# Turning the inner direction of a sort's DVE operations in a graph network kernel

**Profile.** One profiled execution on the slowest core, in us unless ns is written; L12 is line 12 of the kernel. 1 busy time (PEld: TensorE's weight loads), 2 busy tenths in 40 slices (PEclk: granted clock), 3 DMA queues, 4 the chain that ended last, 5 costly groups with the idle time before them and its releaser, 6 DMA issues.

```text
span 2625.1 us, 76025 instructions
## 1 busy us (share of the span) xinstructions
PE 2085.2 (79%) x17354; PEld 1779.2 (68%) x17354; DVE 1663.1 (63%) x5331; ACT 1099.1 (42%) x4051; POOL 1692.2 (64%) x1616
## 2 busy tenths in 40 slices
PE   2795788888888879999999757888887888888872
PEld 2673687787777868888888656666666666666661
DVE  5867777787788565665656665555555555555557
ACT  1100222222233343333333345666666666666653
POOL 0206767777777147777777227777777777777764
PEclk8665889999999989999999779999999999999995
DMA  3003323232323144333333245555555555555541
GB/s 84 1 0 85 83 69 74 70 75 71 76 67 80 44 111 100 93 93 93 94 100 96 53 135 155 159 157 157 157 157 155 158 157 156 159 157 157 156 135 49
DMA packets 286629, 277.49 MB, mean 106 GB/s; under 512 B 76112, under 2 KB 247384, under 8 KB 286552
## 3 DMA queue, kind: packets, MB, share of 16 engines
q0 software_dynamic: 62720, 154.24, 21.7%
q1 hardware_dynamic: 223832, 122.35, 17.2%
HBM read 255.93 MB, written 19.67 MB: 105 GB/s over the span
## 4 chain that ended last, share of the span: by engine, by line
PE 26%; POOL 22%; issue 21%; DVE 15%; DMA 9%; DVEq 5%; ACT 1%; SPq 1%; POOLq 0%; ACTq 0%
POOL msg L678 22%; DMA msg<-rows,picked 8%; PE bank L890 6%; PE bank L870 4%; PE bank L923 3%; PE bank L800 3%; DVE raw L1542 2%; DVE hot L1445 2%; PE bank L879 2%; PE bank L854 2%; DVEq L1466 2%; PE bank L811 1%; DVE rankT L1568 1%; PE bank L856 1%; PE bank L862 1%
## 5 line engine op out<-in xcount | busy, mean ns | idle before, releaser
L678 POOL DMA_INDIRECT msg<-rows,picked x1568 | 1622.4, 1035 | 626.0 <-issue 465.5
L1039 ACT ACTIVATE kept<-bank,weightS 128x128 f32<-128x128 f32 x1372 | 382.3, 374 | 792.1 <-PE bank L879 765.6
L854 PE MATMUL bank<-bwin,kept 128*128 128x128 f32 x1568 | 362.3, 313 | 190.7 <-DMA msg<-rows,picked 80.6
L854 PEld LDWEIGHTS bank<-bwin,kept 128*128 128x128 f32 x1568 | 235.7, 190 | 347.2 <-issue 252.2
L1475 DVE TENSOR_TENSOR S<-S,bank 128x128 f32 x784 | 224.7, 287 | 309.5 <-PE bank L862 299.8
L890 PE MATMUL bank<-Hn,kept 64*128 64x128 f32 x5488 | 374.9, 285 | 1.6 <-DVE S L1514 0.5
L879 PE MATMUL bank<-T,Hn 128*128 128x128 f32 x2744 | 367.3, 284 | 9.5 <-issue 9.5
L870 PE MATMUL bank<-hot,msg 128*128 128x128 f32 x1568 | 261.7, 298 | 124.9 <-DVE S L1487 53.6
L890 PEld LDWEIGHTS bank<-Hn,kept 64*128 64x128 f32 x5488 | 332.0, 192 | 29.7 <-ACT kept L1039 2.5
L879 PEld LDWEIGHTS bank<-T,Hn 128*128 128x128 f32 x2744 | 327.3, 193 | 36.5 <-issue 9.6
L1094 ACT ACTIVATE kept<-bank 128x128 f32<-128x128 f32 x784 | 213.9, 273 | 278.2 <-PE bank L846 258.5
(11 more groups left out here) (232 smaller groups left out, 2073.5 us busy)
## 6 DMA issues: line engine op xcount, KB each, us to landing
bwin<-brows SPq DMA_DIRECT2D x784, 64.0 KB
lines<-lists SPq DMA_DIRECT2D x196, 192.0 KB
msg<-rows,picked POOLq DMA_INDIRECT x1568
rows<-T SPq DMA_DIRECT2D x21, 448.0 KB, 3.7
lines<-lists SPq DMA_DIRECT2D x28, 224.0 KB
picked<-srcT SPq DMA_DIRECT2D x224, 3.5 KB
rows<-Hn SPq DMA_DIRECT2D x7, 448.0 KB, 2.8
brows<-S SPq DMA_DIRECT2D x7, 448.0 KB, 4.4
```

What stands on the lines that cost most here:

```text
L678: pool.indirect_dma_start(out=msg[:, slot, 0:width], out_offset=None, in_=table[:, :], in_offset=bass.IndirectOffsetOnAxis(ap=picked[:, n, ...
L854: pe.matmul(bank[6 + j % 2][:, 0:H], hotT[:, j % 4, :], bwin[:, j % RING, :], start=True, stop=False)
L1039: act.activation(kept[:, w % KEPT, :], got_bank(n, k), ACT.Copy, scale=weightS[:, ds(i * WINDOWS + w, 1)]).then_inc(s_evac, 1)
```

**Timings so far.**

| | before |
|---|---|
| median of 3 runs | 2642.67 us (2634.75 to 2651.54) |
| the profiled execution's own time | 2626.84 us |
| its span | 2625.1 us |
| PE busy | 2085.2 us (79%) |
| DVE busy | 1663.1 us (63%) |
| POOL busy | 1692.2 us (64%) |
| ACT busy | 1099.1 us (42%) |
| mean granted PE clock | 0.922 |

**Reference program.**

```python
h = jnp.maximum(_layernorm(x), 0.0)
# L0: twice, with (W1, b1) and (W2, b2); deg = segment_sum(edge_weight, dst)
xl  = h @ W
msg = xl[src] * (dis[src] * edge_weight * dis[dst])[:, None]
h   = relu(segment_sum(msg, dst) + b)
x   = x + h + res
# L1: once
z = relu(concatenate([h[src], h[dst]], 1) @ W1 + b1)
w = sigmoid(z @ W2 + b2)[:, 0]
out = layernorm(h + segment_sum(w[:, None] * h[src], dst)) * gamma + beta   # added to x
```

**Change tried.** In `entries` the product that fills `entry` runs with the tile as its innermost direction and no longer the window: `member` and `recs` are then read along adjacent elements, and `entry` is written with a step of 98 elements (f32). `ranked` is stored tile by tile: `rank_part` writes it with a step of 49 elements (bf16), and the reduction reads it along adjacent elements. The layout of `member` and of `entry`, the values, the matmuls and the number of instructions stay.

```diff
                 def entries(i, half):
                     at = slice(half * HALF, (half + 1) * HALF)
                     dve.tensor_tensor(placeOf, ...)
-                    dve.tensor_tensor(entry, halves(member, half).rearrange("p w t -> p t w").unsqueeze(2).to_broadcast(
-                                          [P, HALF, RECS, WINDOWS]),
-                                      recs[:, :, ds(i * PER + half * HALF, HALF)].rearrange(
-                                          "p r t -> p t r").unsqueeze(3).to_broadcast([P, HALF, RECS, WINDOWS]),
-                                      ALU.mult).then_inc(s_put, 1)
+                    dve.tensor_tensor(entry.rearrange("p t r w -> p r w t"),
+                                      halves(member, half).unsqueeze(1).to_broadcast([P, RECS, WINDOWS, HALF]),
+                                      recs[:, :, ds(i * PER + half * HALF, HALF)].unsqueeze(2).to_broadcast(
+                                          [P, RECS, WINDOWS, HALF]), ALU.mult).then_inc(s_put, 1)
 
                 def rank_part(k):
                     at = bank_windows(k)
-                    return dve.tensor_tensor(ranked[:, at], bank[6 + k % 2][:, 0:at.stop - at.start],
-                                             member[:, at], ALU.mult)
+                    ws = slice(at.start // PER, at.stop // PER)
+                    return dve.tensor_tensor(ranked.rearrange("p (t w) -> p w t", w=WINDOWS)[:, ws, :],
+                                             by_window(bank[6 + k % 2][:, 0:at.stop - at.start]),
+                                             by_window(member[:, at]), ALU.mult)
 
                 def ranked_last(i, c):
 ...
-                    chain(i, 4, dve.tensor_reduce(rankT[:, :], by_window(ranked).rearrange("p w t -> p t w"),
+                    chain(i, 4, dve.tensor_reduce(rankT[:, :], ranked.rearrange("p (t w) -> p t w", w=WINDOWS),
                                                   AX.X, ALU.add))
```

**Predicted.** The prediction took layer 0 as bound by DVE and PE handing over a bin's sort, 0.8 of DVE changes reaching the end. Stepped writes cancelled the saved stepped reads, sum zero, 2643 us; predicted 2644 us, range 2612 to 2672 us.

**Effect.** Slower: a run takes 2.6% more time than it did.

| | before | after |
|---|---|---|
| median | 2647.11 us (2634.75 to 2663.73, 4 runs) | 2714.03 us (2710.86 to 2728.31, 4 runs) |
| the profiled execution's own time | 2626.84 us | 2713.57 us |
| its span | 2625.1 us | 2711.8 us |
| mean granted PE clock | 0.922 | 0.913 |

The ratio is 1.0258, 95% interval 1.0211 to 1.0304: the change makes the kernel 2.6% slower, about 67 us.

A forecast was written before the change was run, and what follows sets the result against it.

The forecast's parts named there:

- The stage is bound by the hand-over between DVE and PE, and 0.8 of DVE's time reaches the end: Layer 0: PE and DVE hand a bin's sort to each other; about 0.8 of these operations' change reaches the end.
- Reading with adjacent elements takes 0.9 us off the reduction: Rank reduction in layer 0: without the stepped read, 0.66 ns per element, it falls from 2.50 us by 0.9 us.
- The product for the sort's entries stays at 2.5 us, as the write's step costs what the read's did: Two `entry` products per bin: adjacent reads save 0.9 us each, the stepped write costs as much, so 2.5 us stays.
- The rank parts rise by 0.66 ns per element, 0.9 us per bin: Three rank parts per bin: the stepped write was assumed to cost the stepped read's price, 1372 x 0.66 ns = 0.9 us.
- The sum is zero: Per bin: `entry` products unchanged, rank parts +0.9 us, reduction -0.9 us, so the kernel stays at 2643 us.
- The way to slower: the write costs twice the read's price, 2673 us: Stepped writes at twice the read's price: 2.7 us per bin, 38 us x 0.8; chance 0.17 for slower by over 1%.

**Why the prediction was wrong.**

The main cause: after the change three operations per bin (a bin is 28 tiles of 128 edges that are sorted together), which multiply the ranks from PSUM by the membership marks and are called rank parts here, write 2-byte elements with a step of 98 bytes. For the 1372 elements of a bin DVE is busy 6.7 us where it was busy 1.8 us with adjacent writes; the 504-element part lasts 2627 ns in the mean where it lasted 674 ns. That is 68.5 us over 14 bins, in a stage where added DVE time is passed on about whole. The kernel went from 2647.11 to 2714.03 us.

**The stage is bound by the hand-over between DVE and PE, and 0.8 of DVE's time reaches the end.** The mechanism fits the runs, the share was too small. The whole change added 61.5 us to DVE's sort operations and about 67 us to the kernel (56 to 80 us by the interval), a share of 0.9 to 1.3. With the layout of before and 73.8 us of extra adjacent writes at the same place, the kernel became 73 us slower (ratio 1.0277, interval 1.0197 to 1.0357, that is 52 to 94 us). So the loss can be had without any stepped write, and needs no hindrance of other engines by them; a small hindrance within these intervals isn't excluded. The 0.8 had no working behind it: it was a guess from the places of these operations on the chain of waits, which said what those lines carried and not what an added microsecond would do. It is not the step that failed: with 0.8 of 61.5 us the time would still have been 49 us above before.

**Reading with adjacent elements takes 0.9 us off the reduction.** Right: 2502 to 1572 ns, 13.0 us in all, against an estimate of about 1.6 us for one.

**The product for the sort's entries stays at 2.5 us, as the write's step costs what the read's did.** Nearly right: 2498 to 2710 ns, 6.0 us in all. It writes 4-byte elements with a step of 392 bytes. With this half of the change alone the kernel took 2669.32 against 2650.79 us, ratio 1.0061 (1.002 to 1.0102).

**The rank parts rise by 0.66 ns per element, 0.9 us per bin.** This is the step that failed. They rose by 4.9 us per bin, 68.5 us / (14 x 1372) = 3.6 ns per element. The same comes from two lengths of the operation, 504 elements (the first of each pair, as the second overlaps it) and 364: (676 - 526) / 140 = 1.1 ns with adjacent 2-byte writes, (2498 - 1840) / 140 = 4.7 ns with stepped ones. The prediction had the price of a stepped read of 2-byte elements and took it for every stepped write, whatever the width. With the same operations writing f32 (a step of 196 bytes) an element costs (1052 - 798) / 140 = 1.8 ns, 0.7 ns above the adjacent write, close to the 0.66 ns that was assumed, and the kernel took 2655.68 us, ratio 1.0033 (0.9998 to 1.0067). With bf16 at that same step of 196 bytes the part took 2681 ns and the kernel 2739.81 us; with bf16 sources in SBUF in place of f32 from PSUM, in a kernel that leaves the ranks out, the part took 2629 ns. Width and step together are the cause. Why DVE is this slow in such a write wasn't tested, nor any 2-byte step but 98 and 196 bytes.

**The sum is zero.** It was right in form: -13.0 from the reduction and +6.0 from the entries came within 6 us of what was forecast. The rank parts' term was mis-sized, 12.6 us (0.9 x 14) for a measured 68.5 us. With `ranked` alone turned (the rank parts' writes and the reduction's reads) the kernel was as slow as with everything, 2717.27 us, ratio 1.0247 (1.0186 to 1.0308).

**The way to slower: the write costs twice the read's price, 2673 us.** The direction was that of the rival, and the operations meant were among the right ones, but it doubled all stepped writes alike. In fact 4-byte writes kept near the read's price, and 2-byte ones cost 3.6 ns above the adjacent write, over five times the 0.66 ns. The range, which ended at 2672 us, 1 us short even of this rival, didn't reach the time for that reason.

The Trainium skill, "Vector Engine (DVE) Microarchitecture Reference", section 5.2, gives 1.71 ns per column for a destination that hops by 4 KiB at every element and 2.50 ns for one that steps by 24 words, both for uint32/int32 streams. The trace agrees for 4 bytes: 1.8 ns at a step of 49 words lies between them. The 2-byte writes of this kernel took 4.7 ns; to expect a price of the 4-byte size for a bf16 tile was the error.

**What to carry to other kernels.**

A strided write on DVE is not free, and its price depends on the width of the element: before an inner direction is turned, look at the type of the tile that is written, and where a strided write can't be avoided, hold that tile in f32 if it fits. Where the step can stand in the write of a 2-byte tile or in its later read, these runs favour the read; moving it from the read to the write gained 0.9 us in one operation here and cost 4.9 us in three others. The f32 tile only avoided the loss here, it gained nothing over the layout of before. Price what an operation adds to a stage by the stage's period and not by its share of the chain: where two engines hand work to each other, an added microsecond went through about whole though PE was 85% and DVE 78% busy.

**What the runs showed of the hardware.**

DVE's time per element, from two sizes of the same operation in each case, 504 elements (the first of each pair) and 364: 1.1 ns with adjacent bf16 writes, 1.8 ns with f32 writes at a step of 196 bytes, 4.7 ns with bf16 writes at 98 bytes and (2545 - 1874) / 140 = 4.8 ns at 196 bytes. Where two operations follow each other directly, the record of the second can start before the first ends, by about 0.41 us for the stepped bf16 writes and 0.08 us for the adjacent ones, so its length says too much.

PE's granted clock fell although PE had less to do per unit of time. Window 300 to 850 us, before and then after (us, busy and count of PE, PEld, DVE, ACT, POOL; granted clock, DMA share, GB/s):

```profile
300.00:850.00 550.00, 468.15 (x4744) 424.27 (x4744) 431.74 (x856) 159.32 (x577) 406.09 (x324) 0.95 0.30 73
```

```profile
300.00:850.00 550.00, 441.44 (x4185) 397.53 (x4183) 427.94 (x754) 141.30 (x512) 349.30 (x285) 0.90 0.24 64
```

PE was busy 80% of this window and not 85%, and its mean granted clock was 0.90 of full speed (2.4 GHz) and not 0.95; in the trace each stretch has one of two levels, 2.4 or 1.2 GHz, so these means put about a fifth and a tenth of the window at 1.2 GHz. Its busy time over the whole kernel rose from 2085.2 to 2116.8 us with the same 17354 matmuls. The rise lies in the stretch from the first to the last start of the operation that marks the members of a bin (13 bins of layer 0): PE is busy 513.3 us there before and 544.9 us after, at a clock of 0.91 and 0.87. With 73.8 us of adjacent DVE writes added to the kernel before, the clock of the window from 300 to 850 us was 0.91, so it goes with PE's waiting and not with the stepped writes.

The clock may be part of why this stretch grew by 76.0 us for 61.5 x 13 / 14 = 57.1 us of DVE; no run separated that from the spread between executions, and the run with the repeated parts grew by 75.9 us for 73.8 x 13 / 14 = 68.5. The spread has a share: the profiled execution of before was a fast one, and in the two runs with only 6 us more of DVE (the entry product alone turned, and the whole change with f32) the stretch was 630.5 and 631.0 us, 14 us above its 616.2. The spread itself goes with the clock: of 19 executions of the kernel before, the fastest took 2631.84 us at 0.929 over the span and the slowest 2660.45 us at 0.913. Which of the two causes the other isn't shown.
